# Layer 0 of a graph network: the partial sums leave by rows of edges, not by items

## The diff under test

A new table, `row_end`, made on VectorE and brought into one line by TensorE, holds for each of the 782 rows the number of its last item. VectorE no longer copies an item's sums but adds them to the place of its row in a ring of 64 rows, and writes the row's scatter index just before, with an item's own instruction. ScalarE fills the place with zeros beforehand, once per item number, when the scatter of 64 before is done. GpSimd issues one scatter per row; it loads the number of the row's last item from the table and waits for the count of additions to reach it.

```diff
-RING1, RING3 = 128, 64
+RING0, RING1, RING3 = 64, 128, 64
...
-        idx = sb("idx", [P, RING], I32)
+        idx = sb("idx", [P, RING0], I32)
...
-        z_out = view(1024, [RING, P])
+        z_rows = big[:, 8192:8192 + RING0 * P].rearrange("p (r f) -> p r f", f=P)
+        row_end = big[0:1, 24576:24576 + META].bitcast(I32)
...
             barrier(pool)
             ph = EDGE[0]
-            def scatter(turn, k, i, uses):
-
-                if k % GROUP == 0:
-                    held(pool, ph["idx_ready"], uses[0])
-                held(pool, ph["out_ready"], i + 1)
-                held(pool, scattered[k % COPIES], uses[1])
+            def scatter(r, k, free):
+
+                if isinstance(r, int) and r == ROWS - 1:
+                    held(pool, ph["out_ready"], ITEMS)
+                else:
+                    last = pool.value_load(row_end[0:1, bass.ds(r, 1)], min_val=1, max_val=ITEMS)
+                    held(pool, ph["out_ready"], last)
+                held(pool, scattered[k % COPIES], free)
                 pool.indirect_dma_start(sums[k % COPIES], bass.IndirectOffsetOnAxis(ap=idx[:, k:k + 1], axis=0),
-                                        z_out[:, k, :], None, compute_op=ALU.add).then_inc(scattered[k % COPIES], 16)
-            with pool.Fori(0, ITEMS // RING) as turn:
-                for k in range(RING):
-                    scatter(turn, k, turn * RING + k,
-                            (turn * 2 + k // GROUP + 1, turn * (16 * RING // COPIES) + 16 * (k // COPIES + 1)))
+                                        z_rows[:, k, :], None, compute_op=ALU.add).then_inc(scattered[k % COPIES], 16)
+            whole = ROWS // RING0 * RING0
+            with pool.Fori(0, whole - RING0 + 1, RING0) as turn:
+                for k in range(RING0):
+                    scatter(turn + k, k, turn * (16 // COPIES) + 16 * (k // COPIES + 1))
+            for r in range(whole, ROWS):
+                scatter(r, r - whole, 16 * (r // COPIES + 1))
             for k in range(COPIES):
-                pool.wait_ge(scattered[k], 16 * (ITEMS // COPIES + 1))
+                pool.wait_ge(scattered[k], 16 * ((ROWS - k + COPIES - 1) // COPIES + 1))
             barrier(pool)
             for c in range(5):
                 z = big[:, NBT * 128 + c * 1280:NBT * 128 + (c + 1) * 1280].rearrange("p (b f) -> p b f", f=128)
...
+                mm = t.transpose(bank[4][0:1, (c % 4) * P:(c % 4 + 1) * P] if c < 4 else bank[5][0:1, (c % 4) * P:(c % 4 + 1) * P],
+                                 row_last[:, c:c + 1], ident[:])
...
                             act.wait_ge(ph["sum_done"], n - 4 - 3)
                         a.activation(scaled[:, s % 4, :], bank[2 + s % 2][:, 0:P], ACT.Copy,
                                      scale=w_it[:, bass.ds(n - 4, 1)]).then_inc(ph["w_done"], 1)
-                edge_steps(act, 4, lambda turn: None, body)
+                    if live(0):
+
+                        if live(RING0):
+                            act.wait_ge(scattered[k % COPIES], turn * (16 // COPIES) + 16 * (k // COPIES + 2 - RING0 // COPIES))
+                        a.activation(z_rows[:, k % RING0, :], iota[:], ACT.Copy, scale=0.0).then_inc(ph["slot_clear"], 1)
+                for k in range(RING0):
+                    body(k, k, 0, lambda lag: k >= lag)
+                with act.Fori(RING0, ITEMS - RING0 + 1, RING0) as turn:
+                    for k in range(RING0):
+                        body(turn + k, k, turn, lambda lag: True)
+                for k in range(4):
+                    body(ITEMS + k, k, ITEMS, lambda lag: k < lag)
                 barrier(act)
             def edges2():
...
             v.tensor_tensor(br_p[0:1, 2, :], br_r, br_p[0:1, 1, :], ALU.subtract).then_inc(bias_split, 1)
+            splits = split_at[:].rearrange("p (c b) -> p c b", b=NB)
+            link(v.tensor_tensor(splits, F_[:, 1:NB + 1].unsqueeze(1).broadcast_to([P, CHUNKS, NB]), ib, ALU.is_le))
+            link(v.tensor_tensor(splits, splits, dDb, ALU.mult))
+            link(v.tensor_reduce(row_last[:], splits, AX.X, ALU.add))
+            link(v.scalar_tensor_tensor(out=row_last[:], in0=icol[:], scalar=1.0, in1=row_last[:], op0=ALU.add, op1=ALU.subtract))
+
             m_i = big[:, 0:3 * META].bitcast(I32).rearrange("p (c t e) -> p c t e", t=3, e=P)
             m_w = big[:, 0:3 * META].rearrange("p (c t e) -> p c t e", t=3, e=P)
             chunked = lambda a: a.rearrange("p (c e) -> p c e", e=P)
...
+                v.tensor_copy(row_end[0:1, lo * P:lo * P + n], bank[4 + half][0:1, 0:n])
...
                 link(v.tensor_scalar(to_spare[:], src_it[:], -1.0, iota_p[:, 0:1], ALU.mult, ALU.add))
                 link(v.tensor_scalar(to_spare[:], to_spare[:], float(NBT * P), None, ALU.add))
+                regs = [dve.alloc_register(f"zrow{k}") for k in range(RING)]
+
+                def top(turn):
+                    dve.load(regs, row_row[0:1, bass.ds(turn + (LEAD - 6), RING)])
                 def body(n, k, turn, live):
                     if live(0):
...
                                         ALU.is_equal).then_inc(ph["same_ready"], 1)
                     if live(6):
                         s = (k - 6) % RING
+                        slot = dve.snap(regs[k], min_val=0, max_val=ROWS - 1) % RING0
+                        dve.wait_ge(ph["slot_clear"], n - 6 + 1)
+                        dve.wait_ge(ph["spare_done"], n - 6 + 1)
+                        v.tensor_tensor(idx[:, bass.ds(slot, 1)], spare[:, s:s + 1], src_it[:, bass.ds(n - 6, 1)],
+                                        ALU.add).then_inc(ph["idx_ready"], 1)
                         dve.wait_ge(ph["sum_done"], n - 6 + 1)
-                        if live(6 + RING):
-
-                            dve.wait_ge(scattered[s % COPIES], turn * (16 // COPIES) + 16 * ((k - 6) // COPIES - 1))
-                        v.tensor_copy(z_out[:, s, :], bank[4 + s % 2][:, 0:P]).then_inc(ph["out_ready"], 1)
+                        dve.wait_ge(ph["idx_ready"], n - 6 + 1)
+                        if not (isinstance(n, int) and n == 6):
+                            dve.wait_ge(ph["out_ready"], n - 6)
+                        v.tensor_tensor(at(z_rows, slot), bank[4 + s % 2][:, 0:P], at(z_rows, slot), ALU.add).then_inc(ph["out_ready"], 1)
                     if live(1):
                         s = (k - 1) % RING
                         dve.wait_ge(ph["same_ready"], n - 1 + 1)
...
                         v.scalar_tensor_tensor(out=spare[:, s:s + 1], in0=dup[:, s:s + 1], scalar=0.0,
                                                in1=to_spare[:, bass.ds(n - 2, 1)], op0=ALU.is_gt,
                                                op1=ALU.mult).then_inc(ph["spare_done"], 1)
-                    if k % GROUP == 1 and (not isinstance(n, int) or 1 < n <= ITEMS + 1):
-
-
-                        h = ((k - 1) // GROUP - 1) % 2
-                        cols = slice(h * GROUP, (h + 1) * GROUP)
-                        if not isinstance(n, int) or n > RING:
-
-                            for c in range(COPIES):
-                                dve.wait_ge(scattered[c], n * (16 // COPIES) - (16 // COPIES) * 13)
-                        dve.wait_ge(ph["spare_done"], n - 1)
-                        v.tensor_tensor(idx[:, cols], spare[:, cols], src_it[:, bass.ds(n - GROUP - 1, GROUP)],
-                                        ALU.add).then_inc(ph["idx_ready"], 1)
-                edge_steps(dve, 6, lambda turn: None, body)
+                edge_steps(dve, 6, top, body)
                 barrier(dve)
             def edges2():
```

More of the change, by code:

```diff
@@ L203, in gnn_layers @@
         s_f, s_i, copy_to = sb("s_f", [P, 8]), sb("s_i", [P, 4], I32), sb("copy_to", [1, 1], I32)
+        row_last, split_at = setup([P, CHUNKS]), setup([P, CHUNKS * NB])
         s_bb = setup([P, P])
@@ L244, in gnn_layers @@
         sums_in, SUMS_BEFORE = attr_in[8:13], 16 * (ITEMS // RING)
-        EDGE = [Phase("l0", "idx_ready oh_ready t_done ev_done row_done w_done same_ready dup_done spare_done sum_done out_ready"),
+        EDGE = [Phase("l0", "idx_ready oh_ready t_done ev_done row_done w_done same_ready dup_done spare_done sum_done out_ready slot_clear"),
                 Phase("l1", "oh_ready agg_done acc_done t_done ev_done e_done e_ready"),
```

## The program it belongs to

```python
h = relu(layernorm(x))
gathered = h[cols] * A_values[:, None]          # edge_index = [src, dst]; cols = dst, sorted
h = segment_sum(gathered, rows, num_segments=6250)   # rows = src, in no order
h = einsum('md,od->mo', h, W)
h = (h - mean(h)) * rsqrt(var(h) + eps) * gamma + beta   # over the nodes
x = x + relu(h)
```

## Baseline

| what | value |
|---|---|
| time before, median of 3 runs | 6148.15 us (6141.74 to 6151.73) |
| profiled execution: its own time, its span | 6138.91 us, 6137.3 us |
| edges of layer 0, 137 to 1700 us: GpSimd busy | 1288.86 us, 832 operations |
| the same stretch: TensorE busy, granted clock | 1246.06 us, 0.53 of full speed |
| the same stretch: VectorE busy | 913.50 us |
| the same stretch: ScalarE busy | 448.73 us |

### Profiler output for the unedited kernel

The page is one execution under the profiler, slowest core; times in us unless marked ns, Lnnn a source line. Parts: engine busy times, 40 slices in busy tenths (PEclk is TensorE's granted clock), DMA queues, the critical chain, the costliest instruction groups (busy, mean ns, idle before and its releaser), DMA issues. The chain is left out here.

```text
span 6137.3 us, 110376 instructions
## 1 busy us (share of the span) xinstructions
PE 4383.6 (71%) x21433; PEld 3357.4 (55%) x21434; DVE 3467.3 (56%) x11120; ACT 1903.0 (31%) x5420; POOL 3769.0 (61%) x3284
## 2 busy tenths in 40 slices
PE   3888888788635555555678887887886787666767
PEld 2666666566523444444556666666665555444545
DVE  6665565555452333333366666666665666666666
ACT  3322222222212222222233333333334433344333
POOL 2888888888816666666336666666652555555552
PEclk8555555555567777777788888888887666777778
DMA  5666656666544555555434544444442222222221
GB/s 163 99 90 90 90 93 91 90 90 90 69 110 142 156 155 155 156 155 155 151 124 152 160 152 153 156 152 150 155 144 70 44 43 43 42 42 43 43 42 49
DMA packets 789713, 666.80 MB, mean 109 GB/s; under 512 B 409612, under 2 KB 678891, under 8 KB 787474
## 3 DMA queue, kind: packets, MB, share of 16 engines
q0 software_dynamic: 211152, 281.46, 22.7%
q1 hardware_dynamic: 575478, 380.15, 21.9%
q10 hardware_dynamic: 2812, 2.00, 0.1%
HBM read 463.96 MB, written 230.86 MB: 113 GB/s over the span
## 5 line engine op out<-in xcount | busy, mean ns | idle before, releaser
L1491 DVE TENSOR_TENSOR x_and_big<-psum,x_and_big 128x129 f32 (+2 forms) x2496 | 829.4, 332 | 1214.6 <-remote 648.9
L722 POOL DMA_INDIRECT sums<-work,idx x832 | 1288.9, 1549 | 324.0 <-issue 176.7
L754 POOL DMA_INDIRECT G<-table,src_it x832 | 908.0, 1091 | 585.6 <-DVE work L1612 277.3
L754 POOL DMA_INDIRECT G<-table,work x782 | 759.4, 971 | 596.4 <-DVE work L1657 358.8
L754 POOL DMA_INDIRECT x_and_big<-table,work x782 | 745.9, 954 | 444.6 <-issue 198.9
L891 PE MATMUL psum<-work 128*128 128x128 f32 x1664 | 624.9, 478 | 194.7 <-DVE work L1538 121.1
L985 PE MATMUL psum<-x_and_big,oh 128*128 x1664 | 611.8, 533 | 123.6 <-ACT x_and_big L1192 83.7
L1138 ACT ACTIVATE work<-psum,work 128x128 f32<-128x128 f32 x832 | 306.2, 368 | 1070.3 <-PE psum L883 682.2
L891 PEld LDWEIGHTS psum<-work 128*128 128x128 f32 x1664 | 409.5, 305 | 381.0 <-DVE work L1538 259.6
L835 PE MATMUL psum<-We,work 64*128 64x256 f32 x1664 | 328.3, 527 | 391.9 <-ACT work L1117 254.3
L883 PE MATMUL psum<-x_and_big,work 128*128 x1664 | 587.0, 455 | 0.0
(11 more groups left out here) (240 smaller groups left out, 7871.4 us busy)
## 6 DMA issues: line engine op xcount, KB each, us to landing
e_pre<-work SPq DMA_DIRECT2D x208, 512.0 KB
work<-e_pre SPq DMA_DIRECT2D x208, 512.0 KB
G<-e_meta SPq DMA_DIRECT2D x832, 64.0 KB
work<-e_a SPq DMA_DIRECT2D x832, 32.0 KB
e_a<-in_edge_attr_dram SPq DMA_DIRECT2D x51, 488.0 KB
sums<-work,idx POOLq DMA_INDIRECT x832
G<-table,src_it POOLq DMA_INDIRECT x832
sums<-x_and_big POOLq DMA_DIRECT2D x4, 3264.0 KB
```

The lines of the kernel that those rows point to most:

```text
L722: pool.indirect_dma_start(sums[k % COPIES], bass.IndirectOffsetOnAxis(ap=idx[:, k:k + 1], axis=0), z_out[:, k, :], None, compute_op=ALU.ad ...
L754: pool.indirect_dma_start(to, None, tab, bass.IndirectOffsetOnAxis(ap=of[:, n:n + 1], axis=0)).then_inc(quad_in[n // 4 % 4], 16)
L1491: v.tensor_tensor(to, ps, to, ALU.add).then_inc(EDGE[layer]["acc_done"], 1)
```

## Expected

The prediction took the TensorE-VectorE loop as the new bound in layer 0's edges: 832 x 1.88 = 1564 us, 22 more than GpSimd's 1542, plus 5 us for the new table, giving 6175 us, between 6060 and 6280.

## On the chip

Run time went up by 5.7%.

The changed kernel takes 6504.4 us (median of 8 runs, 6494.41 to 6512.44) beside 6150.0 us (8 runs) before: a ratio of 1.0573, with a 95% interval of 1.0562 to 1.0585. It is slower by 354 us; the forecast was 6175 us, with 6280 us as the upper end of its range.

The account below looks back on a forecast made before the run.

Parts of the forecast that it names:

- GpSimd set the pace before, and 50 scatters fewer would free time: Layer 0's edge stage: 832 scatters of 1.854 us take 1542 us, 782 take 1450 us, 92 us less.
- GpSimd's table load and wait are hidden behind the scatter at work: GpSimd, layer 0's edges: the new table load and its wait mostly hide in the 0.30 us gap between scatters.
- The clearing on ScalarE is off the loop: ScalarE's zero filling of ring places was taken to add nothing to the loop between TensorE and VectorE.
- The bound moves from GpSimd to a loop between TensorE and VectorE: Layer 0's edges: the loop grows from 1.53 to 1.84 us, above GpSimd's 1.854 with register work, losing nearly all the gain.
- 1.84 us on this loop: TensorE and VectorE, per item: 0.99 + 0.20 + 0.157 + 0.15 + 0.29 + 0.05 us.
- 0.04 for register work: VectorE's loop: register work for the row's slot may add some 0.04 us an item.
- not 0.20: VectorE: the next step could follow the comparison after about 0.20 us, the pitch of eviction and reduction.
- not 0.31: VectorE: index addition of about 0.157 us, then about 0.15 us waiting for its result, before the sums are added.
- the 0.99 us that the forecast had: TensorE to VectorE: the next comparison starts 0.99 us after the summing matmul, as in the profile before the change.
- The 5 us that the forecast allowed for the new table: Preparation of the new table: an estimated 5 us added to the kernel's time.
- the likelier side of the forecast: Whole kernel: chance of slower 0.50, against faster 0.36 and same 0.14.
- 27 us: Whole kernel: the forecast loss, 22 us from the longer loop and 5 us for the new table's preparation.

## Looking back

### Why the prediction was wrong

**GpSimd set the pace before, and 50 scatters fewer would free time: right.** The forecast was 92 us less if nothing else moved. With a register load begun at another place of its table and an addition of scatter indices moved out of VectorE's chain, both told below, the row-wise kernel took 6088.3 us beside 6147.3 for the kernel before, 59 us less. It was not 92, as even then the loop between TensorE and VectorE with its turns' ends took 1490 us, and 782 scatters need 1447.

**GpSimd's table load and wait are hidden behind the scatter at work: right.** One load of a number takes about 0.30 us and there are 781 of them, yet in the kernel with both mended, where rows were ready, the gap between two scatters stayed 0.30 us.

**The clearing on ScalarE is off the loop: right.** It stayed in place, and the pitch of the items fell from 2.03 to 1.72 us when the index addition was moved on VectorE and GpSimd made to wait for it. In the changed kernel no wait of VectorE in layer 0 ended with the clearing.

**The bound moves from GpSimd to a loop between TensorE and VectorE: right in kind, too small in size, which is the first step that failed.** Each item's summing matmul waits for the addition of sums before it, and the next comparison waits for that matmul. The forecast put 1.84 us on this loop and 0.04 for register work, 1.88 in all; it measured 2.03. The comparison (VectorE's, for the matrix `same`) was followed by the index addition after 0.32 us and not 0.20, and that by the addition of sums after 0.38 and not 0.31. Register work in VectorE's queue is in the loop twice, 98 ns (median) before each index addition and 75 ns before each addition of sums, and each addition starts 0.047 us after its register work ends; no run took this work out. 832 x 0.15 = 125 us were missed here. The matmul and the way to the comparison took the 0.99 us that the forecast had, with a granted clock of 0.50 beside 0.53 before, so TensorE's clock is no part of this miss. Moving the index addition behind the addition of sums alone took 258 us off the changed kernel (6246.8 us); with the load below mended as well, 281 us (6369.1 to 6088.3).

**What the forecast left out, the second step that failed: the register load at the head of VectorE's loop.** The change makes VectorE load the row numbers of 16 items at each turn. In the forecast's sum this load had no term. It took 3.75 us, VectorE stood still for up to 4.3 us a turn, and TensorE and GpSimd ran dry behind it; a turn's end cost 3.79 us beyond the usual pitch, 52 x 3.79 = 197 us. Of the 3.75 us 2.6 come from where the loads begin: at numbers 26, 42, 58 of the table. With the same values in a copy two numbers lower, loaded from 24, 40, 56, the load took 1.15 us and the kernel 6369.1 us, 135 us less; with the copy but the old start it took 3.74 us and 6502.4 us. The Trainium skill, Runtime: NRT & Kernel Launch, section Instruction fetch mechanics, gives about 200 ns a register for TENSOR_LOAD, "even for bulk"; by the section Terms of that page these are loads from HBM. The slow loads here, from on-chip memory, come near that, 3.75 us / 16 = 234 ns; the others do not, 1.10 us / 16 = 69 ns, and the measured rows decide.

The 5 us that the forecast allowed for the new table are not seen: the first scatter started at 140.4 us, beside 142.7 before.

The sum by the traces: a stage of 832 x 1.88 = 1564 us was forecast, 125 from the loop's size and 197 from the turns' ends make it 1886; it measured 1888.7 us from the first scatter to the last.

The main cause of the 354 us is thus two things that the change put into VectorE's chain, not the scatter by rows: the index addition with its register work and wait, and the 16-register load of 3.75 us at each turn. That the kernel would be slower was the likelier side of the forecast, but of the loss it had 27 us. Mending the load gives 135 us back, taking the index addition out of the loop 281 on top of that, and what is left is 59 us faster than before. What makes the start of a load matter, and whether each number of it counts, was not tried in this stage beyond the starts 24 and 26; nor was it tried how much of the index addition's price is the addition and how much its wait.

The ring of 64 places could not cover for this: it lets GpSimd lag behind VectorE, but here VectorE was late, and GpSimd had no rows to send. GpSimd's idle time from the first scatter on grew from 253 to 681 us.

### What to carry to other kernels

When work is cut from the engine that sets the pace, look for the next loop of waits, follow it from start to start through every instruction between, and keep out of it whatever the next engine does not need; here an index addition of 0.16 us cost 0.31 us an item in it (2.03 against 1.72). Count what a loop does once a turn as well: a register load is not busy time in a profile, and shows only as idle time with no cause, as often as the loop turns. Where two engines load from tables by the same helper, compare the durations of their loads; one that stands out by three times is worth a copy of the table at another start.

### What the runs showed of the hardware

In layer 0's edges a load of 16 registers by VectorE from on-chip memory took 1.10 to 1.15 us (medians) where it began at number 24, 40, 56 of the table, and 3.71 to 3.75 us where it began two numbers on. VectorE's loads of the later layers, which begin 4, 8 or 12 numbers past a multiple of 16, had medians of 1.10 us in the changed kernel, with single ones up to 2.0 us. A load of one register by GpSimd took 0.30 us.

GpSimd's queue works ahead of its indirect DMAs. In the kernel with both mended, the load from the table at 1001.05 us and the two waits by 1002.06 us stood ahead of the scatter that started at 1003.77; they went by while the two scatters before it were at work, and the gap between scatters was the 0.30 us that it is between gathers with no wait at all.

From the end of a one-column addition of VectorE, of 0.16 us, to the start of the addition that waits for it, 0.21 to 0.22 us passed. Not all of it is the wait: the wait in the queue ended 0.047 us (median) after the first addition, and 0.075 us of register work came behind it. The Trainium skill, Perfetto Trace Analysis, section DVE / Act Engine Instruction, has the update of a semaphore sent when the write is acknowledged, at the end that the profile reports, and seen by the engines only after that; the 0.047 us agree.
